# Token-major differences of layer 1: partition-shifted DMA copies in place of TensorE transposes

### Which function is being tuned?

```python
xn = _layernorm(x, axis=-1)                       # layer 1
diffs = xn[:, 1:, :] - xn[:, :-1, :]
windows = diffs[:, jnp.clip(idx, 0, S - 2), :]    # 8 per position
mag = jnp.linalg.norm(windows, axis=-1, keepdims=True)
normed = windows / mag                            # 0 where mag is tiny
combined = pos_weights * jnp.tanh(mag * 2.0)
sims = (normed @ guidance.T) / (|normed| * |guidance|)
influence = jax.nn.softmax(sims * 2.0, axis=-1) @ guidance
blended = 0.6 * normed + 0.4 * influence
s = (blended * combined).sum(axis=2) / combined.sum(axis=2)
x = x + s * silu(xn @ ternary(weight).T * scale)
```

### Which lines change?

In chunks 0 to 6, ScalarE's DMA queue copies each normalized tile one partition down into `dif` (the first partition comes from the tile before, across chunks through a row in DRAM), and VectorE subtracts in place. The transposes `e_flip` and the copies `dif_evict` remain in chunk 7 alone. `diffs` still makes `eT`. An `xnt` buffer is now rewritten only after its shifted copy and its own subtraction are done.

```diff
 # ScalarE
+        def shift(c, j):
+            t = 4 * c + j
+            if t >= 5:
+                e.wait_ge(q["num_mm"], t - 3)
+            if j == 0 and c > 0:
+                e.wait_ge(cr[1], 16 * 2 * c)
+                e.dma_start(out=dif[0:1, t % 5, :], in_=row_d).then_inc(q["row"], 16)
+            e.wait_ge(q["ap1_d"], t + 1)
+            e.dma_start(out=dif[1:113, t % 5, :], in_=xnt[j % 2][0:112, :]).then_inc(sh[j % 2], 16)
+            e.dma_start(out=dif[113:128, t % 5, :], in_=xnt[j % 2][112:127, :]).then_inc(sh[j % 2], 16)
+            if j < 3:
+                if t >= 4:
+                    e.wait_ge(q["num_mm"], t - 2)
+                e.dma_start(out=dif[0:1, (t + 1) % 5, :], in_=xnt[j % 2][127:128, :]).then_inc(cr[j % 2], 16)
+            elif c + 1 < LC:
+                if c > 0:
+                    e.wait_ge(q["row"], 16 * c)
+                e.dma_start(out=row_d, in_=xnt[j % 2][127:128, :]).then_inc(cr[j % 2], 16)
 # ScalarE, kvr, after the tanh of block eb
+                    if eb == 0:
+                        shift(L, 0)
+                        shift(L, 1)
+                    elif eb == 2:
+                        shift(L, 2)
+                        shift(L, 3)
                     if 1 <= eb < 3:
                         x1_evict(L, 2 * eb - 2)
                         x1_evict(L, 2 * eb - 1)
 # VectorE
         def ln1_apply(c, j):
             if j >= 2:
                 e.wait_ge(q["x1_tp"], 4 * c + j - 1)
+                if c < LC:
+                    e.wait_ge(q["dif_ev"], 4 * c + j - 1)
+                    e.wait_ge(cr[j % 2], 16 * (2 * c + 1))
+        def token_diffs(c, j):
+            t = 4 * c + j
+            e.wait_ge(sh[j % 2], 32 * (2 * c + j // 2 + 1))
+            if j > 0:
+                e.wait_ge(cr[(j - 1) % 2], 16 * (2 * c + (j - 1) // 2 + 1))
+            elif c > 0:
+                e.wait_ge(q["row"], 16 * c)
+            else:
+                e.wait_ge(q["row0_d"], 1)
+            e.tensor_tensor(dif[:, t % 5, :], xnt[j % 2][:], dif[:, t % 5, :], ALU.subtract).then_inc(q["dif_ev"], 1)
             kv(c, 0)
+            kv(c, 1)
+            token_diffs(L, 0)
             ln1_apply(L, 2)
+            token_diffs(L, 1)
             ln1_apply(L, 3)
-            kv(c, 1)
+            kv(c, 2)
             diffs(L, 0)
             diffs(L, 1)
-            kv(c, 2)
+            kv(c, 3)
+            token_diffs(L, 2)
+            token_diffs(L, 3)
+            kv(c, 4)
             diffs(L, 2)
             diffs(L, 3)
-            kv(c, 3)
-            dif_evict(L, 0)
-            dif_evict(L, 1)
-            kv(c, 4)
-            dif_evict(L, 2)
-            dif_evict(L, 3)
 # TensorE, kvr
                     if 1 <= eb < 3:
                         x1_flip(c - 1, 2 * eb - 2)
                         x1_flip(c - 1, 2 * eb - 1)
-                    elif 3 <= eb < 5:
-                        e_flip(c - 1, 2 * eb - 6)
-                        e_flip(c - 1, 2 * eb - 5)
```

More of the change, by code:

```diff
@@ L80, in build_fused @@
     b_d = dram("b_d", [6, 128, 4096], BF16, "Internal")
+    row_d = dram("row", [1, D], BF16, "Internal")
     es = contextlib.ExitStack()
@@ L148, in build_fused @@
              "cl0", "cl1", "cl2", "cl3", "ld0", "ld1", "ld2", "ld3", "wb0", "wb1", "wb2", "wb3", "st0", "st1",
-             "x0_tp", "x1_tp", "e_tp", "k_mm", "v_mm", "r_mm", "gate_mm", "up_mm", "o_mm", "du_mm", "dn_mm",
+             "x0_tp", "x1_tp", "e_tp", "sh0", "sh1", "cr0", "cr1", "row", "k_mm", "v_mm", "r_mm", "gate_mm", "up_mm", "o_mm", "du_mm", "dn_mm",
              "den_mm", "dots_mm", "gw_mm", "num_mm", "f1_mm", "g_tp", "tot_mm",
@@ L153, in build_fused @@
              "dpre", "bs0_d", "bn0_d", "ap0_d", "t1_d", "x1_d", "bs1_d", "bn1_d", "ap1_d", "col_d", "kv_d",
-             "e_d", "dif_ev", "den_d", "mc_d", "rs_d", "mg_d", "gw_ev", "tg_d", "h_d", "scan_d", "wkv_d", "out_d",
+             "row0_d", "e_d", "dif_ev", "den_d", "mc_d", "rs_d", "mg_d", "gw_ev", "tg_d", "h_d", "scan_d", "wkv_d", "out_d",
              "gnrm_d", "asum_d", "scl_d", "wp_d", "wl_d",
@@ L162, in build_fused @@
     st = [q["st0"], q["st1"]]
+    sh = [q["sh0"], q["sh1"]]
+    cr = [q["cr0"], q["cr1"]]
+    LC = NCH - 1
     def unit_bf(u):
@@ L424, in den @@
             e.wait_ge(q["w_a"], c + 1)
-            e.wait_ge(q["dif_ev"], 4 * c + 4)
+            e.wait_ge(q["x1_ev"], 4 * c + 4)
             o = ps[:, 5, 0:NT]
@@ L437, in dots @@
             if i == 0:
-                e.wait_ge(q["dif_ev"], 4 * c + 4)
+                e.wait_ge(q["e_d"], 4 * c + 4)
             elif i == 1:
@@ L668, in ln0_apply @@
                 e.wait_ge(q["x1_tp"], 4 * (c - 2) + j + 3)
+                e.wait_ge(cr[j], 16 * 2 * (c - 1))
             e.wait_ge(q["r0_p"], 2 * c + j // 2 + 1)
@@ L691, in ln1_apply @@
                 e.wait_ge(q["x1_tp"], 4 * c + j - 1)
+                if c < LC:
+                    e.wait_ge(q["dif_ev"], 4 * c + j - 1)
+                    e.wait_ge(cr[j % 2], 16 * (2 * c + 1))
+            elif j == 0 and c == LC:
+                e.wait_ge(cr[0], 16 * 2 * c)
             elif c + 1 < NCH:
@@ L705, in dif_evict @@
             t = 4 * c + j
-            e.wait_ge(q["e_tp"], t + 1)
+            e.wait_ge(q["e_tp"], j + 1)
             e.tensor_copy(dif[:, t % 5, :], pt[j % 2]).then_inc(q["dif_ev"], 1)
+        def token_diffs(c, j):
[8 more added lines that the diff above has]
+            e.tensor_tensor(dif[:, t % 5, :], xnt[j % 2][:], dif[:, t % 5, :], ALU.subtract).then_inc(q["dif_ev"], 1)
         def kv(c, eb):
@@ L786, in kvr @@
                     e.tensor_copy(xn1T[:, :, XO - 1:XO], xn1T[:, :, XO + T - 1:XO + T]).then_inc(q["col_d"], 1)
+                else:
+                    e.memset(dif[0:1, 0, :], 0.0).then_inc(q["row0_d"], 1)
                 for j in range(3):
```

### What did one profiled run look like?

The page is one execution under the profiler, slowest core; times in us unless marked ns, Lnnn a source line. Parts: engine busy times, 40 slices in busy tenths (PEclk is TensorE's granted clock), DMA queues, the critical chain, the costliest instruction groups (busy, mean ns, idle before and its releaser), DMA issues.

```text
span 1834.0 us, 25587 instructions; the slowest of 8 cores (1824.7 to 1834.0 us)
## 1 busy us (share of the span) xinstructions
PE 1772.4 (97%) x8894; PEld 826.3 (45%) x8894; DVE 726.2 (40%) x1247; ACT 521.5 (28%) x775; POOL 256.7 (14%) x541
## 2 busy tenths in 40 slices
PE   5998999999999999999999999999999999999975
PEld 2443454444444444444444444444444444444432
DVE  2363635434253433433444333443335343352133
ACT  2332233222423223322332223322242322322122
POOL 1101121112110121111210102011100011010022
PEclk9999999999999999999999999999999999999988
DMA  8999889887887867667556664334343443434301
GB/s 153 206 199 197 160 139 201 186 169 165 165 192 171 178 168 191 167 158 194 171 171 175 170 194 157 136 138 162 131 156 126 156 164 123 142 117 138 127 1 46
DMA packets 48220, 287.16 MB, mean 157 GB/s; under 512 B 5728, under 2 KB 6112, under 8 KB 25056
## 3 DMA queue, kind: packets, MB, share of 16 engines
q1 hardware_dynamic: 33840, 190.08, 31.1%
q0 software_dynamic: 14112, 95.43, 30.9%
q10 hardware_dynamic: 144, 0.03, 0.0%
HBM read 336.90 MB, written 44.04 MB: 208 GB/s over the span
## 4 chain that ended last, share of the span: by engine, by line
PE 94%; DMA 3%; POOL 1%; issue 1%; DVE 1%; ACT 0%; POOLq 0%; DVEq 0%; SPq 0%; ACTq 0%
PE ps L573 34%; PE ps L526 18%; PE ps L635 18%; PE ps L620 6%; PE ps L463 6%; PE ps L500 3%; PE ps L444 3%; PE ps L390 2%; DMA ring<-w_gu 1%; DMA tg<-wlT 1%; PE ps L495 1%; PE ps L491 1%; DMA xa<-x 0%; PE ps L473 0%; PE ps L476 0%
## 5 line engine op out<-in xcount | busy, mean ns | idle before, releaser
L573 PE MATMUL ps<-xn0T,ring 128*128 128x512 bf16 x3072 | 687.3, 380 | 10.0 <-ACT sgt L1052 5.0
L573 PEld LDWEIGHTS ps<-xn0T,ring 128*128 128x128 bf16 x3072 | 299.2, 98 | 368.9 <-issue 18.0
L526 PE MATMUL ps<-xn0T,ring 128*128 128x512 bf16 x1536 | 340.3, 381 | 1.4 <-ACT xn0T L941 1.4
L635 PE MATMUL ps<-ring,h 128*128 128x512 bf16 x1536 | 336.4, 379 | 0.0
L838 DVE TENSOR_TENSOR h<-ps,sgt 128x512 bf16<-128x512 f32 x192 | 132.6, 691 | 484.9 <-PE ps L573 388.2
L1052 ACT ACTIVATE sgt<-ps 128x512 bf16<-128x512 f32 x192 | 114.7, 598 | 460.4 <-PE ps L573 459.3
L526 PEld LDWEIGHTS ps<-xn0T,ring 128*128 128x128 bf16 x1536 | 149.7, 98 | 178.2 <-issue 5.6
L635 PEld LDWEIGHTS ps<-ring,h 128*128 128x128 bf16 x1536 | 149.4, 98 | 176.3
L463 PE MATMUL ps<-wl_tern,xn1T 128*128 128x512 bf16 x512 | 117.3, 383 | 0.0
L620 PE MATMUL ps<-ring,trs 128*128 128x512 bf16 x512 | 113.1, 379 | 0.0
L712 DVE TENSOR_TENSOR kvs<-ps,kc 128x512 bf16<-128x512 f32 x64 | 44.1, 690 | 149.9 <-PE ps L526 149.6
(11 more groups left out here) (136 smaller groups left out, 1269.2 us busy)
## 6 DMA issues: line engine op xcount, KB each, us to landing
ring<-b_gu SPq DMA_DIRECT2D x54, 1024.0 KB, 5.3
ring<-w_gu POOLq DMA_DIRECT2D x42, 1024.0 KB, 13.8
ring<-b_kvr SPq DMA_DIRECT2D x36, 768.0 KB, 4.5
ring<-w_d POOLq DMA_DIRECT2D x24, 1024.0 KB, 10.9
ring<-b_d SPq DMA_DIRECT2D x24, 1024.0 KB, 5.1
ring<-w_kvr POOLq DMA_DIRECT2D x28, 768.0 KB, 9.0
out<-tg SPq DMA_DIRECT2D x32, 512.0 KB, 7.0
b_gu<-ring SPq DMA_DIRECT2D x12, 1024.0 KB, 9.8
```

The source lines that it names most:

```text
L526: m = e.matmul(ps[:, KVR_BANKS[n % 6], :], wv[:, k, i, :], xn0T[:, i, :], start=(i == 0), stop=(i == DB - 1))
L573: m = e.matmul(ps[:, (2 * hb + k) % 4, :], wv[:, hb % 2, k, i, :], xn0T[:, i, :], start=(i == 0), stop=(i == DB - 1))
L635: m = e.matmul(ps[:, j, :], h_sb[:, 8 * v + b, j * 128:(j + 1) * 128], wv[:, b, :], start=(v == 0 and b == 0), stop=(v == 2 and b == 7))
```

### How fast was the old version?

| what | value |
|---|---|
| three timed runs | 1850.04, 2100.38, 2127.97 us |
| profiled execution, its own time | 1836.03 us |
| its span on the slowest core (all cores) | 1834.0 us (1824.7 to 1834.0) |
| granted TensorE clock, mean of a core | 0.989 to 0.992 of 2.4 GHz |
| busy TensorE / VectorE / ScalarE / GpSimd | 97% / 40% / 28% / 14% |
| chain that ended last | TensorE 94%, DMA 3%, the rest 1% or less each |
| DMA engines busy, in 40 slices of the span | 8 to 9 tenths in the first 13 slices, then falling to 3 or 4 |

### What was predicted before the run?

TensorE, busy 97% of the span, was taken to set the end. Transposes removed, 12.5 us, less about 2 us for the first chunks gave 10.5 us off, from 1836.0 to about 1826 us, range 1813 to 1842.

### Did it help?

Run time stayed within half a per cent, down by 0.26%.

The changed kernel takes 1831.50 us (median of 20 runs), the kernel before 1836.48 us (20 runs); the ratio is 0.9974, 95% interval 0.9964 to 0.9983. The forecast was 1826 us: 10.5 us off, where 5.0 us came off. Some runs of either kernel are slower, up to 2190 us; the medians are over all runs, the ratio leaves the slow ones out.

A forecast was written before the change was run, and what follows sets the result against it.

The forecast's parts named there:

- The price of the transposes: TensorE in seven of eight chunks: each pair of difference transposes costs 0.89 us, 14 pairs make 12.5 us off.
- About 2 us off: First chunks, DMA engines 80 to 90% busy: about 2 us of the saving lost to copies landing late.
- The wait that was named: Tiles 2 and 3 are normalized only after copies of tiles 0 and 1 land and are subtracted; TensorE wants them at 896.78.
- The room for landing: Before TensorE wants tiles 2 and 3: some 6 us left for copies, after 3.0 us of subtractions and normalizations.
- A quarter of that on a queue of its own should make it: Shifted copies, a quarter of 1 MB loads landing in 5.3 us (converting 13.8), land in time, except perhaps in first chunks.
- Both have idle time: VectorE swaps a 0.65 us copy for a 0.70 us subtraction, ScalarE issues some twelve transfers a chunk; both have room.
- The feared slower case: Copies land in 11 us, seven chunks stall some 5 us each, 22 us lost, about 1858 us; no chance of its own.

### Why was the prediction wrong?

It forecast 10.5 us off and 5.0 us came off (1836.48 to 1831.50 us, ratio 0.9974). The direction was right, and so was the price of a transpose where nothing else binds; the allowance for the first chunks failed. The stage meant below is `kvr`, in which the transposes stood.

**Main cause.** In the first chunks the shifted copies land late, up to 18.7 us after their issue on the slowest core, and VectorE stands waiting for them with work behind it in its program that TensorE needs. In chunk 1 the late copies of tiles 2 and 3 hold up a key-value product that frees a PSUM bank. TensorE waits 3.38 us for it on the slowest core and then runs 3.9 us at a granted clock of 0.58. The stage lasts 47.5 us on average, up to 50.1 us, where it lasted 45.5 us before. With VectorE's order alone changed, so that this product, the next one and the column differences of tiles 2 and 3 stand ahead of the two subtractions, the kernel took 1828.79 us beside 1833.30 us for the changed kernel on the same chip, and the stage 44.7 us beside 48.6 us. The intervals of the two ratios (0.9942 to 0.9967 and 0.9961 to 0.9984) overlap slightly, so the size of this gain is less sure than its place: the wait for the product is on every core of the changed kernel and on none with the other order.

**The price of the transposes, 0.89 us a pair and 12.5 us in all.** Right wherever nothing else binds: the stage that holds them went from 45.01 to 43.23 us in the late chunks, 1.78 us or twice 0.89. In chunk 1 it is not: without any copies that stage still lasts 45.36 us, against 45.46 us before, because TensorE then waits for the converting weight loads instead (2.2 us on one core; the stage lasts 46.4 to 47.4 us on the four cores with such a wait in it, 43.3 to 44.2 us on the others). A kernel with neither transposes nor copies in the first seven chunks saved 315.5 - 304.7 = 10.8 us in the seven stages, and 10.8 us by medians (1837.96 to 1827.18 us). So 1.7 us of the 12.5 could not be had.

**"About 2 us off" for the first chunks.** This is the step that failed: the term was set at 2 us without a working, and the path that it allowed for was the lesser one. The seven stages saved 315.5 - 309.3 = 6.2 us instead of 12.5 (mean of the cores), so the term was 6.3 us (7.3 us in a second profile of the same kernel, on another chip). It is made of those 1.7 us, of the wait for the product and the low clock behind it, 2.9 us in the first profiles (309.3 to 306.4 us when the order was changed) and 4.6 us on the other chip (310.3 to 305.7), and of the wait for normalizing tiles 2 and 3, 1.4 us (305.7 to 304.3 when their transposes came one block later). The parts add up to 6.0 and 7.7 us; they come from different executions. By the slowest core, which sets the time, 5.0 us came off.

**The wait that was named.** The forecast saw only the chain from the first copies to the transposes of tiles 2 and 3. (The room for landing that it read there as some 6 us is 5.5 us: from 888.27 to 896.78, less 3.0.) That wait exists: 0.6 to 2.4 us a core, all told, in chunks 2 to 4; in chunk 1, where the first copies landed within 3.4 us, it cost nothing. When these transposes came one block later, on top of the new order, chunk 2 went from 44.43 to 43.23 us. It is the smaller of the two. The forecast never traced the second pair of copies to its reader and to what stands behind that reader.

**Landing.** "A quarter of that on a queue of its own should make it" scaled the median landing of a 1 MB load by size and took it for a bound. Landing did not go by size. A tile's copy goes in two pieces, 112 rows and 15 rows: those of 224 KB had a median of 4.8 us, those of 30 KB one of 5.8 us. And the median was no bound: the two large pieces of tiles 2 and 3 in chunk 1 took 11.6 and 17.5 us, the small one that came last 18.7 us, in a stretch whose DMA share was 1.03. The Trainium skill says in "DMA: Bandwidth & Descriptors", section "Issuing engines are not separate DMA queues", that transfers started by ScalarE, SyncE or GpSimd run on the same 16 engines and interleave there. The trace fits it: four converting weight loads that GpSimd's queue started from 233.7 to 244.5 us, around those copies, took 8.7 to 17.2 us themselves, while the same copies on the same queue took 2.5 us at least elsewhere. Which of the other transfers delays them was not tried, nor whether a copy in one piece lands sooner.

**"Both have idle time."** VectorE's busy share stayed at 40%, ScalarE's at 28%, and still it was VectorE that TensorE waited for: its idle time lay in front of the subtraction, not where the product was wanted.

**The feared slower case,** copies landing in 11 us in every chunk and 22 us lost, did not come: copies did land that late, but in the first chunks alone, and from chunk 5 on no stage is disturbed. Nor did the copies cost by their traffic or their issue. With copies of the same sizes issued at the same places and waited for only by the window sums much later, the kernel took 1825.99 us, against 1827.18 us with none; the intervals overlap.

### What carries over to other kernels?

When a transfer takes over work of the bounding engine, look at every instruction that will wait for it, and at what stands behind that instruction on its engine. Place the waiter behind the last item that the bounding engine needs soon; here that move alone was worth 4.5 us by medians. Take the landing time from the busiest stretch in which the transfer runs, not from a median over the run, look at the piece that lands last and not at the largest, and count a saving only in stages where nothing else is about to bind.

### What did the hardware show that was not expected?

- Issuing a DMA holds ScalarE for longer than thought. Seven issues in a row took from 450.26 to 456.08 us, 0.2 to 1.0 us each, and the eviction behind them came that much later. The Trainium skill, in "DMA: Bandwidth & Descriptors", section "Issuing engines are not separate DMA queues", calls the time to start a DMA usually small relative to the DMA itself. Here one issue was, but the seven together, 5.8 us, were longer than the copies' median landing of 4.8 us. Taken alone this cost TensorE nothing that can be seen: with all copies issued at the same places and not waited for, the kernel was as fast as with none.
- The smaller piece of a copy landed last. The 30 KB of a tile, issued 0.5 to 2.2 us behind its 224 KB on the same queue, landed after them in all 28 tiles on all eight cores; in chunk 1 on the slowest core it took 18.7 us where the large one took 17.5 us. The trace does not show why.
- A wait of 3.38 us on TensorE cost about 5 us: for 3.9 us after it the granted clock was 0.58 of 2.4 GHz, mostly the lower of its two levels, and 40 matmuls took 10.24 us instead of 8.63.
